# Rebuilding the attention stage of a cross-attention and expert feed-forward kernel: smaller score blocks, column groups, and work moved between engines

### What is the reference?

```python
# x: (64, 64, 256), ctx_1024: (64, 64, 128), float32
y_main, y_dca = y[:, :-16, :], y[:, -16:, :]           # 48 and 16 keys of each batch
q  = _ln((x @ Wq + bq).reshape(b, 64, 16, 16))         # 16 heads of 16, normalised per head
k  = _ln(keys of y_main @ Wk + bk);  v = values        # same for the 48 main keys
k_dca = _ln(...); v_dca = ...                          # same, other weights, for the 16 rest keys
ctx = softmax(q k / 4) v + softmax(q k_dca / 4) v_dca  # two softmaxes
x = x + ctx @ Wo + bo            # q was computed from _layernorm(x)
# then x = x + ffn(_layernorm(x)): router logits, softmax over 8 experts, top-p (0.9),
# and 8 gated experts on the tokens that keep them
```

### Which lines change?

- Scores: each matmul covers four heads (64 rows, 256 columns) instead of eight (128 rows, 512 columns); `kbd`, the keys spread over a block diagonal, is half as large.
- Keys: the host sorts the context so that the 96 main and 32 rest keys of a tile lie together; four matmuls with 32 output partitions each fill `b_qk`, instead of two with 128. Values: eight matmuls of 128 columns write only the half that belongs to even or odd heads, and the result is copied into a zeroed `vbd` on ScalarE (before: four of 256 columns, and a masked product on VectorE).
- Biases of queries and keys are one matmul of 128 rows (124 of them zero) and 512 columns, that of the output has 128 rows too.
- `xn` and `x1n` are made on ScalarE, with a further GpSimd operation that works out minus mean times rstd.
- The rsqrt of the head variances is one GpSimd power on 32 elements a partition; before it was Ln and Exp on ScalarE and four VectorE operations.
- The order of the parts is new on every engine, and there are seven stages instead of six.

```diff
-        STAGES = 6
+        STAGES = 7
 # GpSimd
+            def rstd_heads(tile):
+                pool.wait_ge(ss_done, t + 1)
+                before_tile(pool, qkn_done, t)
+                nc.gpsimd.tensor_tensor(rsq[p][:], ss[p][:], minus_half[:], ALU.pow).then_inc(rsq_done, 1)
             def spread_keys(tile):
-                for b in range(BPT):
-                    l = nc.gpsimd.tensor_tensor(
-                        kbd[p][:, b], kt[p][:, :, b, :].unsqueeze(2).broadcast_to([P, KD, HG, KEYS]),
-                        hmask[:].unsqueeze(1).unsqueeze(3).broadcast_to([P, KD, HG, KEYS]), ALU.mult)
-                l.then_inc(kbd_done, 1)
-            run_tiles(pool, [(4, normalise), (5, rstd2), (0, rstd1), (2, spread_keys)])
+                full = [P, KD * BPT, QUAD, KEYS]
+                nc.gpsimd.tensor_tensor(
+                    kbd[p][:].rearrange("p g b h k -> p (g b) h k"),
+                    kt[p][:].rearrange("p g b k -> p (g b) k").unsqueeze(2).broadcast_to(full),
+                    hmask[:].unsqueeze(1).unsqueeze(3).broadcast_to(full), ALU.mult).then_inc(kbd_done, 1)
+            run_tiles(pool, [(2, spread_keys), (5, rstd2), (1, rstd_heads), (0, rstd1), (3, normalise)])
 # ScalarE
+            def normalise_x(tile):                     # normalise_x1 alike, from rs2, into x1n
+                act.wait_ge(rs1_done, t + 1)
+                before_tile(act, xnt_ps, t)
+                nc.scalar.activation(xn[p][:], acc[:, bass.ds(t, 1), :].rearrange("p o d -> p (o d)"), ACT.Identity,
+                                     bias=rs1[p][:, 0:1], scale=rs1[p][:, 1:2]).then_inc(xn_done, 1)
+            def values_diagonal(tile):
+                act.wait_ge(v_ps, t + 1)
+                before_tile(act, c_ps, t)
+                for odd in (0, 1):
+                    half = slice(odd * KEYS, (odd + 1) * KEYS)
+                    l = nc.scalar.copy(vbd[p][half, :, :, odd, :],
+                                       b_v[half, 0, 0:D].rearrange("p (b a d) -> p b a d", b=BPT, a=PAIRS))
+                l.then_inc(vbd_done, 1)
-            run_tiles(act, [(1, squares), (2, scale_shift), (4, probs_t_first), (3, exponentials), (1, first_rstd),
-                      (0, evacuate_xnt), (4, probs_t_second), (5, evacuate_x1nt), (4, evacuate_context), (5,
-                      evacuate_logits)])
+            run_tiles(act, [(3, values_diagonal), (2, scale_shift), (1, evacuate_xnt), (4, probs_t_first), (3, exponentials),
+                            (6, evacuate_x1nt), (1, squares), (4, probs_t_second), (6, evacuate_logits),
+                            (5, normalise_x1), (4, evacuate_context), (0, normalise_x)])
 # VectorE
             def normalise_heads(tile):
-                dve.tensor_tensor(v, ss[p][:], eps_heads[:], ALU.add)
-                dve.scalar_tensor_tensor(w, y, -0.5, y, ALU.mult, ALU.mult).then_inc(nr_done, 1)
-                dve.tensor_tensor(v, v, w, ALU.mult).then_inc(nr_done, 1)
-                dve.scalar_tensor_tensor(w, v, 1.5, y, ALU.add, ALU.mult).then_inc(nr_done, 1)
-            run_tiles(ve, [(5, residual_stats), (0, stats), (3, subtract_max), (0, normalise_x), (3,
-                      values_diagonal), (1, sum_squares), (5, normalise_x1), (1, normalise_heads), (3, sums)], biases)
+            run_tiles(ve, [(3, subtract_max), (5, residual_stats), (3, sums), (1, sum_squares), (0, stats),
+                           (1, normalise_heads)], biases)
 # TensorE
             def scores(tile):
                 for g in range(KD):
                     for b in range(BPT):
                         rows = slice(b * SEQ, (b + 1) * SEQ)
-                        l = te.matmul(b_s[rows, g, :], qt[p][:, g, rows],
-                                      kbd[p][:, b, g].rearrange("p h k -> p (h k)"), start=True, stop=True)
+                        for r in range(P // (QUAD * HD)):
+                            quad = slice(r * QUAD * HD, (r + 1) * QUAD * HD)
+                            l = te.matmul(b_s[rows, r, g * QUAD * KEYS:(g + 1) * QUAD * KEYS], qt[p][quad, g, rows],
+                                          kbd[p][quad, g, b].rearrange("p h k -> p (h k)"), start=True, stop=True)
+            def project_keys(tile):
+                pe.wait_ge(key_in[p], (tile.i + 1) * 16)
+                before_tile(pe, qkn_done, t, ago=1)
+                for n in range(QUAD):
+                    w = wkm_s if n * group < BPT * KEYS_MAIN else wkd_s
+                    te.matmul(b_qk[n * group:(n + 1) * group, 0, D:2 * D], ck[p][:, n * group:(n + 1) * group], w[:, 0:D],
+                              start=True, stop=False)
+            def queries(tile):
+                pe.wait_ge(xnt_done, t + 1)
+                for k in range(KD):
+                    te.matmul(b_qk[:, 0, 0:D], xnt[p][:, k, :], wq_s[:, k, :], start=False, stop=False)
+                te.matmul(b_qk[:, 0, :], rmask[:], bias_r[:, 0:2, :].rearrange("p a d -> p (a d)"),
+                          start=False, stop=True).then_inc(qk_ps, 1)
             def values(tile):
                 for b in range(BPT):
+                    for c, w in ((cm, wkm_s), (cd, wkd_s)):
+                        for odd in (0, 1):
+                            o = D + odd * P
+                            l = te.matmul(b_v[odd * KEYS:(odd + 1) * KEYS, 0, b * P:(b + 1) * P], c[p][:, b, :],
+                                          w[:, o:o + P], start=(c is cm), stop=(c is cd))
-            run_tiles(pe, [(5, project), (3, scores), (1, keys_queries), (2, transpose_heads), (4, probs_t_first),
-                      (0, transpose_x), (4, probs_t_second), (2, values), (5, transpose_x1), (4, attend), (5,
-                      route_logits)])
+            run_tiles(pe, [(3, scores), (1, project_keys), (2, transpose_heads), (1, transpose_x), (5, project),
+                           (4, probs_t_first), (6, transpose_x1), (1, queries), (4, probs_t_second), (6, route_logits),
+                           (4, attend), (2, values)])
```

More of the change, by code:

```diff
@@ L16 @@
 HG = P // HD
+QUAD = 4
 PAIRS = HEADS // 2
@@ L82, in xattn_ffn_kernel @@
         vb_sum = sb("vb_sum", [P, KD])
-        hmask = sb("hmask", [P, HG])
-        pmask = sb("pmask", [P, D])
+        hmask = sb("hmask", [P, QUAD])
         rmask_f = sb("rmask_f", [4, P])
-        rmask = sb("rmask", [4, P], f32r)
+        rmask = sb("rmask", [P, P], f32r)
         hilo = sb("hilo", [4, 2])
@@ L91, in xattn_ffn_kernel @@
         bias_u = sb("bias_u", [4, 3, D])
-        bias_r = sb("bias_r", [4, 3, D], f32r)
+        bias_r = sb("bias_r", [P, 3, D], f32r)
         gsum = sb("gsum", [P, 4, HEADS])
@@ L96, in xattn_ffn_kernel @@
         eps_model = sb("eps_model", [P, 1])
-        eps_heads = sb("eps_heads", [P, 2 * HEADS])
         hold = sb("hold", [P, 3])
-        cm = [sb(f"cm{p}", [P, BPT * 2, KEYS]) for p in (0, 1)]
-        cd = [sb(f"cd{p}", [P, BPT * 2, KEYS]) for p in (0, 1)]
+        ck = [sb(f"ck{p}", [P, P]) for p in (0, 1)]
+        cm = [sb(f"cm{p}", [P, BPT, KEYS]) for p in (0, 1)]
+        cd = [sb(f"cd{p}", [P, BPT, KEYS]) for p in (0, 1)]
         st1, st2 = sb("st1", [P, 6]), sb("st2", [P, 6])
@@ L109, in xattn_ffn_kernel @@
         xnt = [sb(f"xnt{p}", [P, KD, P]) for p in (0, 1)]
-        sq = [sb(f"sq{p}", [P, 2 * D]) for p in (0, 1)]
+        sq = [sb(f"sq{p}", [P, 2 * HEADS, HD + 1]) for p in (0, 1)]
         ss = [sb(f"ss{p}", [P, 2 * HEADS]) for p in (0, 1)]
-        rsq = [sb(f"rsq{p}", [P, 3, 2 * HEADS]) for p in (0, 1)]
+        rsq = [sb(f"rsq{p}", [P, 2 * HEADS]) for p in (0, 1)]
         qkn = [sb(f"qkn{p}", [P, 2 * D]) for p in (0, 1)]
-        vbd = [sb(f"vbd{p}", [P, BPT, D]) for p in (0, 1)]
+        vbd = [sb(f"vbd{p}", [P, BPT, PAIRS, 2, HD]) for p in (0, 1)]
         qt = [sb(f"qt{p}", [P, KD, P]) for p in (0, 1)]
         kt = [sb(f"kt{p}", [P, KD, BPT, KEYS]) for p in (0, 1)]
-        kbd = [sb(f"kbd{p}", [P, BPT, KD, HG, KEYS]) for p in (0, 1)]
+        kbd = [sb(f"kbd{p}", [P, KD, BPT, QUAD, KEYS]) for p in (0, 1)]
         mx = sb("mx", [P, 2, HEADS])
@@ L196, in xattn_ffn_kernel @@
         prep = sem("prep")
-        ctx_in = [sem("ctx_in0"), sem("ctx_in1")]
+        key_in, value_in = ([sem(f"{n}_in{p}") for p in (0, 1)] for n in ("key", "value"))
         st1_done, mv1_done, rs1a_done, rs1_done = sem("st1_done"), sem("mv1_done"), sem("rs1a_done"), sem("rs1_done")
@@ L226, in xattn_ffn_kernel @@
         LOW_V = TILES // 2
-        PREP_ALL = 16
+        PREP_ALL = 17
         class Tile:
@@ L343, in _, with load_keys, load_values @@
                 sp.dma_start(dst, src).then_inc(prep_in, 16)
-            for dst, src in ((ident_s[:], ident), (hmask[:], head_mask), (pmask[:], pair_mask)):
+            for dst, src in ((ident_s[:], ident), (hmask[:], head_mask)):
                 sp.dma_start(dst, src).then_inc(const_in, 16)
             sp.wait_ge(zeroed, 1)
-            def load_ctx(tile):
+            def load_keys(tile):
+                before_tile(sp, qk_ps, tile.t)
```

(142 more changed lines are left out.)

21 lines of the change are left out of this document (6 added, 15 removed).

### What did one profiled run look like?

The page is one execution under the profiler, slowest core; times in us unless marked ns, Lnnn a source line. Parts: engine busy times, 40 slices in busy tenths (PEclk is TensorE's granted clock), DMA queues, the critical chain, the costliest instruction groups (busy, mean ns, idle before and its releaser), DMA issues. The chain is left out here.

```text
span 1090.3 us, 22110 instructions
## 1 busy us (share of the span) xinstructions
PE 888.2 (81%) x6904; PEld 744.5 (68%) x6905; DVE 812.7 (75%) x1544; ACT 354.3 (32%) x737; POOL 609.3 (56%) x507
## 2 busy tenths in 40 slices
PE   2888989988899988308897998998997988979990
PEld 1455555555555555207887997987997987979980
DVE  4687899999999996586767568658668658686650
ACT  1244444444444443203332222323232323322320
POOL 1455655656556555336566557557557566566552
PEclk9799999999999998558999999998999999999995
DMA  7001111111111110221324333332432424322331
GB/s 221 10 21 30 30 33 39 29 29 29 30 37 34 29 33 27 87 67 36 98 45 107 55 54 82 71 58 40 107 52 43 109 45 107 55 38 50 60 54 24
DMA packets 75845, 60.08 MB, mean 55 GB/s; under 512 B 44425, under 2 KB 70809, under 8 KB 74777
## 3 DMA queue, kind: packets, MB, share of 16 engines
q0 software_dynamic: 20160, 28.24, 15.4%
q1 hardware_dynamic: 50776, 26.58, 8.5%
q10 hardware_dynamic: 4864, 4.75, 1.3%
HBM read 37.13 MB, written 22.42 MB: 55 GB/s over the span
## 5 line engine op out<-in xcount | busy, mean ns | idle before, releaser
L478 POOL DMA_INDIRECT out<-y,idx_s x104 | 169.5, 1629 | 175.7 <-DMA out<-y,idx_s 151.5
L425 POOL TENSOR_TENSOR kbd<-kt,hmask 128x1024 f32<-128x1024 f32 x64 | 122.1, 1929 | 73.8 <-ACT kt L553 73.8
L638 ACT CAST h_hi<-hf 128x512 fp32r<-128x512 f32 x104 | 64.5, 620 | 288.0 <-DVE hf L987 253.5
L1209 PE MATMUL b_gate<-xh,w_hi 128*128 128x256 f32 x416 | 129.6, 311 | 33.2 <-DVE xl L944 14.9
L468 POOL DMA_INDIRECT gat<-rows,idx_g x108 | 119.1, 1103 | 52.7 <-issue 39.9
L1209 PE MATMUL b_gate<-xh,w_lo 128*128 128x256 f32 x416 | 122.6, 295 | 0.0
L1209 PE MATMUL b_gate<-xl,w_hi 128*128 128x256 f32 x416 | 122.5, 295 | 0.0
L1209 PE MATMUL b_up<-xh,w_hi 128*128 128x256 f32 x416 | 120.8, 290 | 0.0
L1209 PE MATMUL b_up<-xl,w_hi 128*128 128x256 f32 x416 | 120.5, 290 | 0.0
L1209 PE MATMUL b_up<-xh,w_lo 128*128 128x256 f32 x416 | 120.1, 289 | 0.0
L1224 PE MATMUL b_down<-w_hi,h_hi 128*128 128x256 f32 x416 | 118.1, 284 | 1.9 <-DVE h_lo L971 1.8
(11 more groups left out here) (165 smaller groups left out, 2253.4 us busy)
## 6 DMA issues: line engine op xcount, KB each, us to landing
w_raw<-w_ffn SPq DMA_DIRECT2D x8, 1536.0 KB, 6.5
rows<-x1n SPq DMA_DIRECT2D x32, 128.0 KB, 1.8
out<-acc SPq DMA_DIRECT2D x32, 128.0 KB, 1.8
cm<-ctx_t SPq DMA_DIRECT2D x64, 48.0 KB, 1.9
acc<-x ACTq DMA_DIRECT2D x1, 2048.0 KB, 12.3
gat<-rows,idx_g POOLq DMA_INDIRECT x108
out<-y,idx_s POOLq DMA_INDIRECT x104
acc<-x ACTq DMA_DIRECT2D x1, 1536.0 KB, 6.8
```

Of the source, the lines that this page charges most:

```text
L425: l = nc.gpsimd.tensor_tensor(kbd[p][:, b], kt[p][:, :, b, :].unsqueeze(2).broadcast_to([P, KD, HG, KEYS]), hmask[:].unsqueeze(1).unsqueez ...
L478: nc.gpsimd.indirect_dma_start(out, bass.IndirectOffsetOnAxis(idx_s[u.par][:, s:s + 1], 0), y[u.par][:, s, :], None, compute_op=ALU.add).t ...
L638: nc.scalar.copy(h_hi[u.par][:, 2 * half:2 * half + 2, :], hf[half][:]).then_inc(h_hi_done, 1)
L1209: l = te.matmul(b[:, 0, mm * UNIT:(mm + 1) * UNIT], w[wp][:, o:o + P], xs[u.par][:, k, :], start=first, stop=(k == KD - 1 and w is w_lo))
```

### How long did it take before?

| what | before |
|---|---|
| median of 3 runs | 1090.55 us |
| span of the profiled execution | 1090.3 us |
| PE, DVE, ACT, POOL busy over the span | 81%, 75%, 32%, 56% |
| one step (start of `qkn` L790 to the next one, timeline at 225 us) | 12.67 us |
| per step, DVE: max, subtraction and sums of the scores (L735, L739, L798) | 4.06 us |
| per step, PE: keys matmuls (L1083, L1084) | 1.30 us |
| per step, PE: each of the three bias matmuls (L1061, L1085, L1089) | 0.38 us |
| per step, POOL: product of `pr` and `rc` (L395, L397) | 2.09 us |
| one `xn` on DVE (L754) | 0.40 us |
| one addition on POOL with one element a partition (L406) | 0.19 us |

### What was predicted before the run?

The prediction took the loop through the single `b_qk` as the new limit, a step of about 9.6 us. 32 steps times 3.0 us is 96 us; with the seventh stage's cost, 88 us less: 1002 us, range 975 to 1045 us.

### Faster or slower?

The edit cost 7.3% of the run time.

| | before | after |
|---|---|---|
| median | 1091.36 us (4 runs) | 1172.72 us (4 runs) |
| ratio | | 1.0732, 95% interval 1.0701 to 1.0764: slower |
| span of the profiled execution | 1090.3 us | 1171.3 us |
| one step, mean of 31 (first to last `qkn`) | 12.43 us | 15.03 us |
| end of the attention stage (start of `lmax`) | 448.9 us | 525.4 us |

Of the 81 us, 76.5 arose before the attention stage ended, and 31 steps times 2.60 us are 80.5. A shorter way from the last `qkn` to the end of the stage (30.1 us against 36.6) gives 6.5 us back, a later first `qkn` (29.4 us against 26.9) costs 2.5. Routing and experts hardly changed.

A forecast was written before the change was run, and what follows sets the result against it.

The forecast's parts named there:

- VectorE sets the pace before, and the change takes 5.5 of its 12 us a step away: Attention stage: VectorE has about 12 of a 12.67 us step; dropped and moved operations leave it about 6.5, no longer binding.
- The 1.99 us of `x1n` and the 1.89 us of the 32-element addition were time held by GpSimd's `kbd` products: VectorE, attention stage: both operations run beside `kbd` products of 1.93 us each, were read as held by GpSimd, and go away.
- TensorE comes down to about 8 us of work a step: TensorE, attention stage: from 11.2 us, saving about 1.0 on scores, 1.2 on values, 0.7 on keys, 0.4 on biases.
- The new limit is the loop through `b_qk`, 8.2 us plus the power: Attention step: TensorE 5.7 us, squares 0.6, sums 0.7, `qkn` 0.7, handovers 0.5, plus the power; step about 9.6 us.
- 1 to 1.5 us for the power of 32 elements: GpSimd, head variances: assumed from a one-element power of 0.55 us against 0.19 for an addition.
- The worst case that the prediction named: GpSimd power at 0.36 us per further element: about 11.7 us, GpSimd 17.4 us a step, about 1245 us; slower overall 0.11.
- Only the attention stage moves; the seventh stage costs a step, about 10 us: Whole kernel: routing and experts stay; the added stage costs one step, about 10 us, and slower filling steps give little.
- the forecast gain: Whole kernel: 88 us less, from 32 attention steps times 3.0 us, with the seventh stage costing about 10 us.

### Why was the prediction wrong?

The main cause of the measured slowdown is the GpSimd power of 32 elements a partition. It takes 5.44 us and lies in a loop that each step has to go round: `b_qk`, a single buffer, is filled with keys and queries, squared, summed, and read out into `qkn` with the result of the power, and only then may the next keys go in. With only the head rsqrt put back to Ln, Exp and four small VectorE operations, the changed kernel took 979.7 us instead of 1172.7, against 1090.9 before: the step went from 15.03 to 9.03 us.

- **VectorE sets the pace before, and the change takes 5.5 of its 12 us a step away**: right in the main. From 150 to 350 us VectorE was busy 191.6 us in the kernel before and 91.3 after, over steps of 12.43 and 15.03 us: 11.9 and 6.9 us a step, 5.0 less. With the old rsqrt back a step came down to 9.03 us. The step of 12.67 us from which the sum started was a single one; the mean of 31 was 12.43.
- **The 1.99 us of `x1n` and the 1.89 us of the 32-element addition were time held by GpSimd's `kbd` products**: the traces bear it out. These lines are from the step of the kernel before that starts at 224.7 us:

```profile
232.93 3.81 POOL L425 TENSOR_TENSOR kbd<-kt,hmask 128x1024 f32<-128x1024 f32 x2 [2.26 <-ACT kt L553]
233.07 1.91 DVE L765 TENSOR_SCALAR x1n<-acc,mv,rs 128x256 f32 x1
...
234.91 1.89 DVE L782 TENSOR_TENSOR rsq<-ss,eps_heads 128x32 f32<-128x32 f32 x1
```

  The two products run from 232.93 to 236.74; `x1n` ends at 234.98, just behind the first of 1.93 us, and the addition at 236.80, just behind the second. With the new kernel and the old rsqrt the same addition took 0.19 us beside no product.
- **TensorE comes down to about 8 us of work a step**: right at the full clock. With the old rsqrt back and the clock at 1.00 it was busy 200.0 of 225 us, 8.0 us a step; the scores took 1.09 us (estimate 0.94) and the values 1.09 (estimate 1.2). In the changed kernel as it stands, with the clock at 0.81, it was 10.1.
- **The new limit is the loop through `b_qk`, 8.2 us plus the power**: the mechanism was right, the close size partly luck. With the power cut to 4 columns (1.025 us) the step was 9.13 us against 9.2 by the sum; with the whole power and TensorE's clock held at 1.00 it was 13.53 against 13.6. But in that last run TensorE's part was 5.1 us and not 5.7, and the handovers and queues between the engines 1.0 and not 0.5, so two misses cancelled.
- **1 to 1.5 us for the power of 32 elements**: this is the step that failed. The only row at hand gave 0.55 us for one element against 0.19 for an addition, and I took most of the difference as paid once, without a row that showed it. It took 5.44 us, and 5.43 to 5.48 in the old kernel too: 0.54 for the first column and 0.158 for each further one (4.90 / 31). The worst case that the prediction named, 0.36 us for each further element and 1245 us in all, was too dark, but it was the right question. Two points of a line were needed and one was there; a range of 975 to 1045 us had no room for that. By the same sum (an estimate) a step equal to before allows a power of 12.43 - 8.2 = 4.2 us, so anything above that was already slower.
- **The clock does not appear in the prediction, whose sum so took it as staying at 1.00**: missed, and it made the loss larger. While the power runs, TensorE waits about 4.6 us, and the matmuls behind the wait run at the granted level 0.50 at first. With seven needless matmuls in the wait the clock stayed at 1.00, the step fell from 15.03 to 13.53 us and the kernel from 1172.7 to 1129.8. Against the 9.03 us with the old rsqrt, the 32-element power thus adds 4.5 us a step at the full clock and 1.5 us more through the clock. The rest of the change had taken 3.4 us off the 12.43, so 2.60 us of loss remain.
- **Only the attention stage moves; the seventh stage costs a step, about 10 us**: the first is right (641.4 and 645.9 us behind it). The second did not show as a loss: from the last `qkn` to its end the stage took 30.1 us against 36.6. Which parts became shorter there was not taken apart. For this reason among others the forecast gain was too small even for a short power: with the power of 4 columns the attention stage ended 113 us earlier than before (335.8 against 448.9 us), where the prediction had 88 us for a power of 1 to 1.5 us.

The kernel before with nothing changed but its rsqrt, made by the power, took 1216.3 us instead of 1090.9, and a step 16.18 us instead of 12.43. So the price of the power does not come from the rest of the change.

### What carries over to other kernels?

Price an operation by the shape in which it will run: a row of one element tells a fixed cost and one element, not what the second costs, and here each further element of a power cost 85 times an element of a product. When the busiest engine is relieved, look for the loop that passes through a single buffer, write it as a sum with the new operation in it, and ask at which length of it the gain is gone; here that was 4.2 us. A wait that leaves TensorE idle can be paid twice, once as a wait and again in matmuls at the lower clock behind it; here the second part was 1.5 us a step.

### What did the runs show of the hardware that was not expected?

- **The power on GpSimd grows by the element.** 0.54, 1.025 and 5.44 us for 1, 4 and 32 elements a partition: 0.158 us each. A product of 1024 elements took 1.89 us, 0.00185 us each. The Trainium skill, GPSIMD Engine Reference, "Elementwise — side-by-side cycle accounting", puts a two-input elementwise operation at about 2.6 cycles an element, which at the 1.2 GHz that it uses there is an estimate of 2.2 ns; the product's 1.85 ns is near that, the power's 158 ns is of another kind.
- **A wait of about 4.6 us in every step cost 1.5 us more through TensorE's clock.** Needless matmuls of 3.3 us in the wait gave it back and made the kernel 43 us faster.
- **Some VectorE operations are held until the GpSimd instruction ends.** In the kernel before with its rsqrt made by the power, one `x1n` that started 0.67 us behind the first `kbd` product took 1.38 us (170.03 to 171.41, the product ending near 171.29), while before, begun right behind it, it took 1.91. That agrees with the Trainium skill, SBUF — State Buffer, "SBUF: two separate sides", by which GpSimd and certain VectorE operations (those in a 2-port perf mode or with two SBUF inputs) share a port pair that whoever starts first holds for its whole instruction. One `x1n` of the kernel before whose record starts 0.03 us ahead of the product was held all the same (2.08 us, from 170.17). Other operations were not held: in the changed kernel the statistics of 0.42 us (`st` from `acc`, at 228.59) ran inside a `kbd` product (227.73 to 229.62).
- **Narrow matmuls do run side by side.** The scores as eight matmuls of 64 rows, 64 output partitions and 256 columns took 1.09 us a step, against 1.94 us for four of 128 rows and 512 columns. In MATMUL rows of the trace, sixteen of 256 columns took 1.09 us, 0.07 each, where fourteen full-size ones of 256 columns (128 rows, 128 output partitions), the needless ones in the wait, took 3.29 us, 0.235 each.
